# Sample weights from PSUM and a moved query in a four-layer attention and convolution kernel

**Trace summary.** One profiled execution on the slowest core, in us unless ns is written; L12 is line 12 of the kernel. 1 busy time (PEld: TensorE's weight loads), 2 busy tenths in 40 slices (PEclk: granted clock), 3 DMA queues, 4 the chain that ended last, 5 costly groups with the idle time before them and its releaser, 6 DMA issues. The chain is left out here.

```text
span 25317.6 us, 343722 instructions
## 1 busy us (share of the span) xinstructions
PE 19762.4 (78%) x119756; PEld 16440.8 (65%) x119756; DVE 16493.8 (65%) x29201; ACT 11390.1 (45%) x28980; POOL 17700.9 (70%) x16455
## 2 busy tenths in 40 slices
PE   2677977688777986679777887779867897778878
PEld 1566765676656775667656766567746676567767
DVE  6677557665677656775676656776567656766563
ACT  2344444544444444444445444444445444454442
POOL 0677777777777777777777777777777767777720
PEclk9879988899878998799888998799977998789999
DMA  6736665476646776466645766467664776457667
GB/s 197 193 109 205 199 192 134 130 229 194 179 123 175 214 205 157 115 206 205 184 125 144 226 197 178 121 184 212 200 149 116 216 209 171 130 156 226 201 196 226
DMA packets 2409563, 4511.69 MB, mean 178 GB/s; under 512 B 569345, under 2 KB 1603073, under 8 KB 2259585
## 3 DMA queue, kind: packets, MB, share of 16 engines
q1 hardware_dynamic: 1882224, 3395.74, 44.8%
q0 software_dynamic: 525312, 1076.89, 17.0%
q10 hardware_dynamic: 272, 16.78, 0.2%
HBM read 2908.00 MB, written 1596.46 MB: 178 GB/s over the span
## 5 line engine op out<-in xcount | busy, mean ns | idle before, releaser
L1245 POOL DMA_INDIRECT at_G<-table,at_idxg x16416 | 17586.9, 1071 | 6134.5 <-issue 4956.4
L1294 ACT ACTIVATE at_E<-at_S,at_mx 128x64 f32<-128x64 f32 x16384 | 4057.7, 334 | 1679.6 <-DVE at_mx L1403 1671.9
L1438 DVE SCALAR_TENSOR_TENSOR at_x<-kc_attention,kc_pb,at_x 128x256 f32<-128x256 f32 x1024 | 495.1, 483 | 5732.2 <-PE kc_attention L1375 5517.2
L1350 PE MATMUL kc_attention<-kc_ident,at_M 128*128 128x128 f32 x16384 | 2806.3, 342 | 1737.1 <-DVE at_M L1411 1737.0
L1350 PEld LDWEIGHTS kc_attention<-kc_ident,at_M 128*128 128x128 f32 x16384 | 2641.8, 252 | 1910.3 <-issue 1891.7
L1341 PE MATMUL kc_attention<-at_vals,at_PT 128*128 128x68 f32 x16384 | 2341.2, 303 | 913.4 <-DVE at_S L1395 684.7
L1341 PEld LDWEIGHTS kc_attention<-at_vals,at_PT 128*128 128x128 f32 x16384 | 2274.5, 220 | 1074.8 <-issue 700.4
L1300 ACT ACTIVATE at_KM<-kc_attention,kc_headmask 128x256 f32<-128x256 f32 x4096 | 1605.3, 475 | 2830.8 <-PE kc_attention L1350 2830.6
L1411 DVE TENSOR_TENSOR at_M<-at_G,at_wtsc 128x2048 f32<-128x2048 f32 x1024 | 2342.2, 2287 | 699.6 <-DMA at_G<-table,at_idxg 626.3
L366 PE MATMUL kc_ring<-kc_wkv,tb_xn 128*128 128x256 f32 x9216 | 2259.1, 393 | 330.6 <-DVE tb_T L382 273.0
L1365 PE MATMUL kc_attention<-at_KM,at_Qm 128*128 128x256 f32 x8192 | 2213.3, 418 | 204.3 <-ACT at_KM L1300 203.2
(11 more groups left out here) (228 smaller groups left out, 29736.2 us busy)
## 6 DMA issues: line engine op xcount, KB each, us to landing
table<-tb_T SPq DMA_DIRECT2D x2304, 256.0 KB
pl_mt<-pool_matrices SPq DMA_DIRECT2D x576, 596.0 KB
at_G<-table,at_idxg POOLq DMA_INDIRECT x16416
cv_xr<-x_padded SPq DMA_DIRECT2D x288, 640.0 KB
st_x<-in_x SPq DMA_DIRECT2D x288, 512.0 KB, 6.8
tb_x<-in_x SPq DMA_DIRECT2D x288, 512.0 KB, 7.8
x<-cv_x SPq DMA_DIRECT2D x288, 512.0 KB
dc_x<-x SPq DMA_DIRECT2D x576, 256.0 KB, 3.9
```

The source lines that it names most:

```text
L1245: pool.indirect_dma_start(self.G[n % 2][:, i, :, :].rearrange("p a c -> p (a c)"), None, entries, bass.IndirectOffsetOnAxis(ap=self.idxg[n ...
L1294: last = act.activation(self.E[:, p, h, p2, :], self.S[:, p, h, p2, :], ACT.Exp, bias=self.mx[:, i:i + 1])
L1350: mm = pe.matmul(self.kt_ps[:, p * P:(p + 1) * P], self.M[:, corner, 0, p * 2 * HEADS:(p + 1) * 2 * HEADS, :].rearrange("p n d -> p (n d)" ...
```

**Starting point.**

| what | value |
|---|---|
| time, median of 3 runs | 25,308.91 us (25,289.75 to 25,325.66) |
| profiled execution, span from first to last instruction | 25,317.6 us |
| TensorE matmul busy | 19,762.4 us (78%) |
| GpSimd busy | 17,700.9 us (70%) |
| VectorE busy | 16,493.8 us (65%) |
| ScalarE busy | 11,390.1 us (45%) |
| granted TensorE clock, mean | 0.883 |

**Task.**

```python
def one(im, x0, x1, y0, y1, wx0, wx1, wy0, wy1):          # bilinear sample
    def g(yi, xi):
        valid = ((yi >= 0) & (yi < Hi) & (xi >= 0) & (xi < Wi)).astype(im.dtype)
        v = im[:, jnp.clip(yi, 0, Hi - 1), jnp.clip(xi, 0, Wi - 1)]
        return v * valid[None]
    return g(y0, x0) * (wy0 * wx0)[None] + g(y0, x1) * (wy0 * wx1)[None] + g(y1, x0) * (wy1 * wx0)[None] + g(y1, x1) * (wy1 * wx1)[None]
...
k_sel = _grid_sample_zeros(k, grid)                       # one sample per pixel and head
v_sel = _grid_sample_zeros(v, grid)
...
dots = jnp.einsum('wnqd,wnkd->wnqk', q, kw) * SCALE       # windows of 8 x 8, 4 heads of 16
dots = dots + bias.transpose(2, 0, 1)[None]
attn = jax.nn.softmax(dots, axis=-1)
out = jnp.einsum('wnqk,wnkd->wnqd', attn, vw)
```

**Modification.** The weights of M go to PSUM. The second half of bank 0 becomes `w_ps`; ScalarE copies into it the weights of four groups (`WGR`), 256 elements per partition, once every four groups, after KM; M reads them there. The query result `q_ps` moves to the second half of bank 3. As that bank also takes the transposed E and the transposed output, the query matmul moves behind y, ScalarE's copy to `Qm` moves from the head of the next step to n + .75 of this one, and TensorE's wait for `Qm` moves from the key transposes to the head of the step.

```diff
+WGR = 4
...
-        self.q_ps = bank[:, 0, 2 * P:2 * P + GP * Q]
+        self.w_ps = bank[:, 0, 2 * P:2 * P + WGR * GATHERS * CORNERS]
+        self.q_ps = bank[:, 3, 2 * P:2 * P + GP * Q]
...
+        def weights(n):
+            k, first = n // NGR, n % NGR * GATHERS * CORNERS
+            act.wait_ge(self.x_loaded[k % 2], (k // 2 + 1) * 48)
+            if n:
+                act.wait_ge(self.samples_used, n)
+            act.activation(self.w_ps, self.wtsc[:, k % 2, first:first + WGR * GATHERS * CORNERS], ACT.Copy).then_inc(self.weights_ready, 1)
+
         act.wait_ge(self.qb_ready, 1)
+        weights(0)
+        queries(0)
         for n in range(NGROUP + 2):
             w, u, v = n, n - 1, n - 2
-            if w < NGROUP:
-                queries(w)
             pace.upto(n)
...
                 last.then_inc(self.km_ready, 1)
+                if (w + 1) % WGR == 0 and w + 1 < NGROUP:
+                    weights(w + 1)
             pace.upto(n + .5)
...
+            pace.upto(n + .75)
+            if w + 1 < NGROUP:
+                queries(w + 1)
             pace.upto(n + .875)
...
             w, u, v = n, n - 1, n - 2
+            if w < NGROUP:
+                pe.wait_ge(self.qm_ready, w + 1)
             if v >= 0:
                 pe.wait_ge(self.e_ready, v + 1)
...
             if w < NGROUP:
-                pe.wait_ge(self.qm_ready, w + 1)
                 pe.wait_ge(self.samples_used, w + 1)
...
                 mm.then_inc(self.dots_ready, 1)
-                if w + 1 < NGROUP:
-                    queries(w + 1)
             pace.upto(n + .625)
...
                 mm.then_inc(self.y_ready, 1)
+            if w + 1 < NGROUP:
+                queries(w + 1)
             pace.upto(n + .875)
...
-                if place == 0:
-                    dve.wait_ge(self.x_loaded[k % 2], (k // 2 + 1) * 48)
+                if w % WGR == 0:
+                    dve.wait_ge(self.weights_ready, w // WGR + 1)
                 dve.wait_ge(self.gathered[place], pos["gathered"] + (k + 1) * (16 * GATHERS))
-                weights = self.wtsc[:, k % 2, place * GATHERS * CORNERS:(place + 1) * GATHERS * CORNERS]
+                weights = self.w_ps[:, w % WGR * GATHERS * CORNERS:(w % WGR + 1) * GATHERS * CORNERS]
```

More of the change, by code:

```diff
@@ L1192, in __init__ @@
          self.max_ready, self.s_ready, self.e_ready, self.ptps_ready, self.pt_ready, self.o_ready, self.rec_ready, self.att_ready, self.atps_ready,
-         self.at_ready, self.y_ready, self.y_used, self.x1_ready, self.wqs_ready, self.qb_summed, self.qb_ready) = (m.sem(n) for n in (
+         self.at_ready, self.y_ready, self.y_used, self.x1_ready, self.wqs_ready, self.qb_summed, self.qb_ready, self.weights_ready) = (m.sem(n) for n in (
              "samples_used", "summed", "kv_ready", "q_ready", "qm_ready", "ktps_ready", "km_ready", "dots_ready", "dots_used",
              "max_ready", "s_ready", "e_ready", "ptps_ready", "pt_ready", "o_ready", "rec_ready", "att_ready", "atps_ready",
-             "at_ready", "y_ready", "y_used", "x1_ready", "wqs_ready", "qb_summed", "qb_ready"))
+             "at_ready", "y_ready", "y_used", "x1_ready", "wqs_ready", "qb_summed", "qb_ready", "weights_ready"))
         self.x1_stored = [m.sem(f"x1_stored{i}") for i in range(2)]
```

**After the run.** New time over old: 0.972, so faster.

The time after is 24,600.1 us, median of four runs (24,581.6 to 24,644.4), against 25,299.3 us before; the ratio is 0.972 (95% interval 0.9705 to 0.9738), 2.8% faster, about 700 us.

What follows compares the result with a forecast made beforehand. No engine bounds the whole run; late gathers on GpSimd and the attention chain alternate as limit. 425 + 100 - 25 = 500 us off the profiled span gives 24,818 us, or 24,810 us on the runs' scale; range 24,500 to 25,260 us.

Steps and rivals of the forecast that it cites:

- (1): GpSimd's gathers under M: with weights in PSUM they are no longer held, gaining 1.15 us per group.
- (2): M's 626 us of waits for gathers: GpSimd's time counts only there, worth 425 us, 312 of them in dc.
- (3, 4): M's own time on VectorE stays unchanged; ScalarE's 256 weight copies, 100 us, are hidden.
- (5): Query matmul behind y on TensorE: y starts 0.52 us sooner where the loop decides; 100 us taken.
- (6): TensorE's wait for Qm at the head of a group: mostly swallowed, costing 25 us.
- A: The gather stall moves on to other two-input operations: gain only 50 to 250 us, 25,170 us; chance 0.14.
- B: M holds gathers whatever its operands, or freed time rests in GpSimd's waits for M: 25,310 us; chance 0.09.
- C: TensorE's new wait for Qm loses 1.25 us per group in tb, pl, sp, fi: 670 us, 25,560 us; chance 0.09.
- its sign: What would show the slower case: TensorE's transposes of E idle for Qm over 500 us in tb to fi.
- can make that up: ScalarE, busy 45% of the span, was said to absorb the delay of work queued behind Qm, 0.66 us.

Runs made afterwards that it cites:

- e10: The changed kernel, with M reading its weights from SBUF in every other group; 24,905 us, ratio 0.9840.
- e2: The kernel before with M's weights in PSUM, copied for every group, query and Qm left in their old places; 24,884 us, ratio 0.9827.
- e4: The kernel before with three gather buffers in place of two; 25,171 us, ratio 0.9944.
- e5: The changed kernel with three gather buffers in place of two; 24,608 us, ratio 0.9707.
- e3: The changed kernel with the query matmul put back ahead of y; 24,873 us, ratio 0.9829.
- e1: The changed kernel with M's weights left in SBUF and not copied, so only the query and Qm move; 25,190 us, ratio 0.9955.
- e7: The changed kernel with Qm copied at n + .875, behind all other stages' work of the step; 24,651 us, ratio 0.9728.
- e6: The changed kernel with Qm copied directly behind AT at n + .5, ahead of other stages' work on ScalarE; 25,367 us, ratio 1.0014.

**Why the prediction was right, and where it was off.**

**The gathers (1).** Predicted 1.15 us per group; measured (1071 - 997) ns x 16,416/1,024 = 1.19 us. M is what held them, and its second SBUF operand is the reason (e10). That the size fits is in part luck, since two errors cancel. In the trace of before the gathers that overlap M are 1.23 us per group above the 956 ns of a free one, and in after nothing; all other gathers are 0.61 us per group above it before and 0.66 us after. So M cost 1.23 us, less than the 1.48 us (1.15 + 0.33) that my 1.15 assumes, and what the others took back is 0.04 us and not the 0.33 that I had given to lines 1415 and 1419. By the Trainium skill, "SBUF — State Buffer", "Who interferes with whom", an instruction with two SBUF inputs keeps a GpSimd instruction that reads SBUF waiting. The traces agree: 2.38 us under such an M, 0.94 us under the other (e10). The inference there that `tensor_tensor` does not stall descriptor generation does not hold for these gathers as a whole, which take their indices from SBUF; which part of a gather is held, no row shows.

**What that is worth (2).** Predicted 425 us, 312 of them in dc; e2 measured 421 us. By the stage table it gains 8 x (469.0 - 435.5) = 268 us in dc, 51 us in co, whose part I had booked in dc, and 114 us in cv. That GpSimd's time counts only in part was right: in e2 its gathers are busy 1,254 us less, for 421 us. That it counts through M's waits alone is not shown: in e2 M's idle time falls by 353 us, less than the gain, and in e4 and e5 by more than the gain.

**M and the copies (3, 4).** M did not become longer (2,287 to 2,279 ns). The Trainium skill, "VectorE: DVE Perf Modes", section on the TRN2 errata, gives a PSUM source 62 cycles more; here they do not show. M waited for the copies 68.9 us in all, as long as it had waited for the weights' load before (70.1 us).

**The query behind y (5).** This is the step that was off: 100 us taken, 272 (e3) to 283 us (e2) measured with the gathers free. The link was right: the median loop of st is 20.58 us in before and e2 and 20.51 in e3, with the query ahead of y, and 20.09 in after and e1, with y first, whatever the gathers do. What was wrong is where it counts and for how much. I took 100 us of the loop's possible 175, since I thought that the gathers would be nearly the limit afterwards; I counted st and co in full, cv and tb by half, and pl, sp and fi at nothing. Measured against e2, an image gains 12 us in co, 10 in tb, 4 to 5 each in cv, pl, fi and sp with sf, only half a microsecond in st, and loses 5 in dc. Why pl gains at all, no run tells. Alone, the move gave nearly my 100 us (114 us), but that is luck too: there the gathers were still held (e1), while my sum was for free ones, and by the stage table 10 of its 17 us per image came from pl, sp, sf and fi, which I had counted at nothing. I had not seen that the two parts help each other: 421 + 114 = 535 us apart, about 700 together.

**The clock, which I had left out.** This is over the first seven images of each trace. The prediction prices every link of its loops at one clock. In after 13 of 56 loops of st are longer than 21 us, and in each the dots ran at a granted clock near 0.55 and took 3.5 to 3.6 us; in e2 it is 1 of 56. So most of the 0.49 us of the short loops is lost again, which is why st gains so little. co gains 0.92 us per group, more than the query's 0.52. In e3 the query holds y up by 0.66 us there on average, by 0.52 us where the granted clock is 1.0 and by 0.99 us where it is 0.5, and the time that co spends at 0.5 is 178 us per image in e2, 176 in e3 and 152 in after. Whether the shorter loop raised the clock, and how much of the 700 us came this way, no run separates.

**The wait for Qm (6).** It came, 1.04 us in the loop of st where I had said half a microsecond, and 292 us in all. I had counted 25 us for it. That it was swallowed, as predicted, is in keeping with e7, which made it 463 us without a loss that can be told; what the 292 us cost, no run shows by itself.

**Rivals.** A: other operations still hold gathers in dc (1,082 ns there), but M's wait fell all the same. B is out by e2 and e10. C's price was not paid in after: the 292 us in all are under the 500 us of its sign. But e6 shows its mirror image: what was dear there is not what waits for Qm, but what stands behind Qm on ScalarE. I had passed over that in one sentence ("can make that up"); a quarter of a step decides over some 750 us.

**What to carry to other kernels.**

Where GpSimd issues indirect DMAs near its limit, look at how long those are under each VectorE instruction: one operand in PSUM can free them without making the instruction itself longer. Two limits that take turns hide each other's gain, so try two edits together before one is judged by itself. A loop that gets shorter may meet another granted clock (lower in st, higher in co), so count all its rounds and not the typical one. When an instruction that waits is moved on an in-order engine, price what is queued behind it, not only who waits for it.

**What was not expected of the hardware.**

A held gather ends 0.82 us after the instruction that holds it, whenever it began: M ended at 12011.05 and the gather at 12011.87 in the earlier trace rows, at 6661.49 and 6662.31 in e10. In the whole trace of before, 875 M have a gather that begins under them, and 98% of the last such gathers end 0.81 to 0.84 us after their M. So by estimate some 0.12 us of a gather's 0.94 us lie ahead of the hold and the rest behind it. And the hold needs no long instruction: with M out of the way, a gather under line 1430, 0.69 us long, takes 1.06 us, and it too ends 0.82 us after that line.
